# Attention scores issued for all four strips at once, their maxima in one operation, and the next slot's rows transposed ahead of the scores

## The chip, the cores and the metric

The kernel runs on one core of one Trainium2 chip. The metric is the device time of one execution in microseconds (us). A core has TensorE (PE; its weight loads are shown apart as PEld), VectorE (DVE), ScalarE (ACT), GpSimd (POOL) and SyncE (SP), which run side by side and meet through semaphores.

## The reference

The input `x` is 32 images of 128 rows by 256 features; `ctx` has the same shape. Five attention blocks with 16 heads of 16 features follow each other, with norms, a feed-forward part and a mixture of experts between them:

```
scores = jnp.einsum('bqhd,bkhd->bhqk', q, k)
scores = jnp.where(mask == 0, jnp.float32(-1e+20), scores)
attn = jax.nn.softmax(scores / jnp.sqrt(jnp.float32(EMBED)), axis=-1)
out = jnp.einsum('bhqk,bkhd->bqhd', attn, v).reshape(B, S, E)
attention = out @ w_out + b_out
x = layernorm(attention + query, g1, beta1)
ff = jax.nn.relu(x @ w_ff1 + b_ff1) @ w_ff2 + b_ff2
```

That is block 0 (keys masked). Block 1 has no mask, block 2 a causal mask on x itself, block 3 no mask and a router behind it; then come 8 experts with the best 2 taken for each row; block 4 has a window mask, a gate and an RMS norm.

## The kernel before, in words

**Stages.** Blocks 0 to 3 (here called layers) run as 128 slots, each for one image and one layer: 8 iterations of 16 slots. Slots 0 to 3 of an iteration are layer 0 of its four images, 4 to 7 layer 1, 8 to 11 layer 2, 12 to 15 layer 3. This first stage fills the span from 0 to about 1530 us. The experts follow (71 tiles of rows), and then the last stage: 32 slots, one for each image, of layer 4, from about 2130 us to the end.

**A slot.** Every engine has a program of its own in a fixed order that is written out by hand. In one slot the engines work on several slots' parts at once: `now` is the slot, `nxt` the one behind it, `prev` the one before it, `ff` two and `rk_` three before it. TensorE's usual order is: `scores(now)`, `xt(nxt)` (rows of the next slot transposed into the bank `ps_xv`), `av(prev)` (probabilities times values, 64 small matmuls), `maxima_t(now)` (the transpose of the maxima, which waits for VectorE), `project_v(nxt)` and `project_qk(nxt)`, `scores_t(now)` and `wo(prev)`.

**Scores twice.** `scores` makes bfloat16 scores of all 16 heads in the four PSUM banks of `ps_s`, one bank for each strip g of 32 partitions. VectorE takes the row maxima of them (`maxima`). `scores_t` then makes the exact scores, transposed, in the same four banks, with the maxima taken off, and ScalarE's `exps` reads bank after bank, so that a slot's `scores` must wait until the slot before has no exponential left to read from the bank. Four counts of `probs_ready` belong to a slot, one for each bank. A masked layer has a 512 column matmul into each bank ahead (`masked`).

**Exceptions.** In slots 3 to 6 (`ff_behind`) the output matmuls of layer 0's feed-forward part (`ff_output`) stand between `scores` and `maxima_t`. In slots 15, 0, 1 and 2 the router's matmuls stand behind `scores`, in slot 7 the `rank` matmuls.

VectorE's order in a slot is `maxima(now)`, the norm's statistics (`norm_stats`), `normalise(prev)` (a reciprocal and a product, `oT`), `norm_apply`, `vz_evac(nxt)`, `qk_lo(nxt)` and the sum with the residual. In slots 3 to 6 two norms stand ahead of `normalise(prev)`. GpSimd makes `qbd` (the queries spread out by head, `expand`) once ScalarE has brought q and k out of PSUM. The last stage has the same functions in an order of its own (`run_c`), with a gate, a mean and the gathers of the experts' rows in each slot.

Of the kernel before, what the change touches and what calls it, by code (L numbers as in the profile page):

```python
# [8 lines left out]
BF16 = mybir.dt.bfloat16  # L9
I32 = mybir.dt.int32  # L10
U32 = mybir.dt.uint32
ALU = mybir.AluOpType
ACT = mybir.ActivationFunctionType
AX_X = mybir.AxisListType.X

P = 128
# [12 lines left out]
TPI = LAYERS * NS  # L29
# [13 lines left out]
ROWS = 32  # L43
PAIR = ROWS // HD
BANKS = P // ROWS
SLOTS = H // BANKS
# [33 lines left out]
def program(nc, a, out, ctx):  # L80
# [9 lines left out]
    def wait(eng, s, value):  # L90

        if isinstance(value, int) and value <= 0:
            return
        eng.wait_ge(s, value)

    def wait_apart(eng, sem_, value):


        wait(eng, sem_, value)
        if not isinstance(value, int):  # L100
            eng.sem_inc(waits_met, 1)
# [7 lines left out]
    ps_s = psum("ps_scores", [4, 512])  # L109
# [59 lines left out]
    qbd = [cv([KC, PAIR, P]) for _ in range(2)]  # L169
# [36 lines left out]
    qT, kT = sb("qT", [KC, P]), [sb(f"kT{i}", [KC, P]) for i in range(2)]  # L206
# [12 lines left out]
    mb = sb("mb", [P], BF16)  # L219
# [10 lines left out]
    one_b = sb("one_b", [1], BF16)  # L230
# [85 lines left out]
    scores_ready = sem("scores_ready")  # L316
# [307 lines left out]
    def _(pe):  # L624
# [105 lines left out]
        def masked(n, g, w, x_):  # L730
            mm(ps_s[:, g, :].rearrange("p (h k) -> p h k", h=SLOTS), w, x_.unsqueeze(1).to_broadcast([P, SLOTS, P]),  # L731
               start=True, stop=False)

        def scores(n):

            t, l, p = n["t"], n["l"], n["p"]
            mask = LAYER[l]["mask"]
            wait(pe, qk_sb, t + 1)
            wait(pe, qbd_ready, t + 1)
            if l == 0:  # L740
                wait(pe, kmask_ready, n["j"] * NS + n["s"] + 1)
            for half in range(2):
                wait(pe, probs_ready, 4 * (t - 1) + 2 * half + 2)
                strips = range(2 * half, 2 * half + 2)
                for g in strips:
                    if mask == "keys":
                        masked(n, g, one_b[:].to_broadcast([P, P]), kmask[n["s"]])
                    elif mask is not None:
                        masked(n, g, ident_b[:], mask[:])
                for u in range(SLOTS):  # L750
                    c, e = u // PAIR, u % PAIR
                    for g in strips:
                        at_strip = slice(ROWS * g, ROWS * (g + 1))
                        q_ = qbd[p][at_strip, c, e, :].bitcast(BF16).rearrange("p (k two) -> p two k", two=2)[:, 1, :]
                        k_ = kT[p][at_strip, 0 if l == 4 else c, :].bitcast(BF16).rearrange("p (k two) -> p two k", two=2)[:, 1, :]
                        last = mm(ps_s[:, g, P * u:P * (u + 1)], q_, k_, start=mask is None and u == 0,  # L756
                                  stop=u == SLOTS - 1, tile_position=(ROWS * g, 0))
                last.then_inc(scores_ready, 1)

        def scores_t(n):  # L760

# [119 lines left out]
        def run(i, tau, t, first, last):  # L881
            at_ = parts(i, tau, first, last)
            now, prev, ff, rk_, nxt = at_(0), at_(-1), at_(-2), at_(-3), at_(1)
            ranked = routed(at_, 8)

            u_of = lambda n: n["j"] * 2 * NS + (0 if n["l"] == 0 else NS) + n["s"]
            ff_behind = rk_["ok"] and rk_["l"] == 0

            def w_free():

                wait(pe, ln_step, 5 * (prev["t"] - 1) + 1)
                if ff_behind:
                    wait(pe, ffln_step, 5 * (rk_["j"] * NS + rk_["s"]) + 1)
                if rk_["ok"] and rk_["l"] == 3:
                    wait(pe, rt_lg, rk_["j"] * NS + rk_["s"] + 1)
                if ranked:
                    wait(pe, rt2_step, RT2 * ranked["j"] + 2)

            if first and tau == 0:
                pe.wait_ge(ld_const, 32)  # L900
                pe.wait_ge(consts_ready, 1)
                xt(now)
                project_v(now, True)
                project_qk(now)
            if now["ok"]:
                scores(now)
            if rk_["ok"] and rk_["l"] == 3:
                if first and rk_["s"] == 0:
                    pe.wait_ge(ld_router, 16 * 2)
                router(rk_, u_of(rk_), tail=not ff["ok"])  # L910
            if ranked:
                rank(ranked, ff["t"] if ff["ok"] else NT - 1)
            if ff_behind:

                ff_output(rk_)
                now["ffwait"] = rk_["j"] * NS + rk_["s"] + 1
                maxima_t(now)
                av(prev)
                if ff["l"] == 0:
                    fxt(ff, 2)  # L920
                scores_t(now)
                xt(nxt)
                wo(prev, False, w_free)
                project_v(nxt, first and nxt["s"] == 0)
                project_qk(nxt)
            else:
                if nxt["ok"]:
                    xt(nxt)
                if prev["ok"]:
                    av(prev)  # L930
                if now["ok"]:
                    maxima_t(now)
                if nxt["ok"]:
                    project_v(nxt, first and nxt["s"] == 0 and nxt["l"] > 0)
                    project_qk(nxt)
                if now["ok"]:
                    scores_t(now)
                if ff["ok"] and ff["l"] == 0:
                    fxt(ff, 3)
                if prev["ok"]:  # L940
                    wo(prev, first and tau - 1 == 0, w_free)
                if ff["ok"] and ff["l"] == 3:
                    fxt(ff, 3 if nxt["ok"] else 0)
            if ff["ok"] and ff["l"] == 0:
                ff_hidden(ff, u_of(ff))
# [303 lines left out]
    def _(dve):  # L1249
# [71 lines left out]

        def maxima(n):
            t = n["t"]
            for half in range(2):
                wait(dve, scores_ready, 2 * t + half + 1)
                last = V.tensor_reduce(mb[:].rearrange("p (g r) -> p g r", g=BANKS)[:, 2 * half:2 * half + 2, 0:SLOTS],  # L1326
                                       ps_s[:, 2 * half:2 * half + 2, :].rearrange("p g (h k) -> p g h k", h=SLOTS),
                                       AX_X, ALU.max, negate=True)
            last.then_inc(maxima_ready, 1)

        def normalise(n):

# [362 lines left out]
    def _(pool):  # L1695
# [28 lines left out]

        def mask_row(n):
            wait_apart(pool, mask_loaded[n["s"]], 16 * (n["j"] + 1))
            wait_apart(pool, scores_ready, 2 * (n["t"] - TPI + 1))
            G.tensor_scalar(kmask[n["s"]][0:1, :], kmi[n["s"]][0:1, :], 0.0, NEG, ALU.is_equal, ALU.mult).then_inc(kmask_ready, 1)

        def root(kind, step, value, done):  # L1730
# [165 lines left out]
```

## Time and profile before

| | before |
|---|---|
| median of 3 runs | 2612.47 us |
| lowest and highest | 2605.62 and 2615.38 us |
| the profiled execution, its own time | 2615.38 us |
| its span | 2613.5 us |
| its mean granted TensorE clock | 0.965 |

The profile is of one execution, which is the slowest of the three. Its time is 1.9 us over its span and 2.9 us over the median. In a row of the profile, "[0.36 <-ACT pt_all L1120]" says that the engine was idle for 0.36 us ahead of the row and what released it. A row of the timeline merges equal instructions: x8 is eight of them, and its second number is the time from the first one's start to the last one's end. The granted clock is given in parts of full speed.

### The profile page before, as it was taken

The numbers are of one execution on the slowest core, as the hardware profiler recorded it, in microseconds if no ns is written. First come the engines' busy times: TensorE is split into PE (matmuls) and PEld (weight loads), VectorE is DVE, ScalarE is ACT, GpSimd is POOL, SyncE is SP. The second block draws the span as 40 slices with busy tenths as digits, with TensorE's granted clock in tenths as the row PEclk, the third lists the DMA queues.
The fourth block names the chain that finished last, engine by engine and source line by source line (L and its number), as shares of the span: only waits on it lengthen the run. The fifth ranks groups of instructions, "written<-read, shape, count | busy, mean of one in ns | idle before, by whom it ended". The sixth has DMA issues, their size and how long they took to land. (4 is left out here: it accounts for less than half of the span.)

```text
span 2613.5 us, 78679 instructions
## 1 busy us (share of the span) xinstructions
PE 2343.6 (90%) x29712; PEld 1922.1 (74%) x29713; DVE 1579.9 (60%) x3628; ACT 1050.1 (40%) x2612; POOL 917.6 (35%) x1158
## 2 busy tenths in 40 slices
PE   6899899899899899899899977999999968888897
PEld 4777677777677677677677766999999946666665
DVE  4676676676676676676676663111111138888887
ACT  2344344244343344343343334555555523333332
POOL 3344354354354354354453443000000024444442
PEclk9999999999999999999999998999999979999998
DMA  9200000000000000000000006111111111111110
GB/s 216 79 3 26 2 20 25 2 20 24 2 21 24 6 19 22 6 19 22 7 18 6 10 34 216 42 36 36 36 36 36 36 47 42 46 44 46 40 46 21
DMA packets 84506, 93.92 MB, mean 36 GB/s; under 512 B 23296, under 2 KB 75680, under 8 KB 84128
## 3 DMA queue, kind: packets, MB, share of 16 engines
q1 hardware_dynamic: 74432, 63.00, 8.1%
q0 software_dynamic: 9440, 27.29, 3.3%
q8 instruction: 192, 3.15, 0.5%
q14 instruction: 58, 0.48, 0.1%
q10 hardware_dynamic: 384, 0.01, 0.0%
HBM read 62.21 MB, written 28.05 MB: 35 GB/s over the span
## 5 line engine op out<-in xcount | busy, mean ns | idle before, releaser
L1326 DVE TENSOR_REDUCE mb<-ps_scores 128x8 bf16<-128x1024 f32 x320 | 377.3, 1219 | 97.2 <-PE ps_scores L756 94.9
L1709 POOL TENSOR_TENSOR qbd_all<-qT,consts 128x512 fp32r<-128x512 f32 x160 | 168.9, 1055 | 721.0 <-ACT kT L1106 319.5
L1335 DVE RECIPROCAL rs<-ps_o 128x256 f32<-128x256 f32 x160 | 280.7, 1754 | 45.5 <-PE ps_o L811 42.3
L1120 ACT ACTIVATE pt_all<-ps_scores 128x512 f32<-128x512 f32 x512 | 264.0, 604 | 79.4 <-PE ps_scores L784 79.4
L964 PEld LDWEIGHTS ps_scores<-tiles,w_now 128*128 128x128 f32 x2272 | 266.1, 193 | 5.7 <-ACT w_now L1191 1.3
L964 PE MATMUL ps_scores<-tiles,w_now 128*128 128x128 f32 x2272 | 266.7, 276 | 1.5 <-ACT w_now L1191 0.9
L974 PE MATMUL ps_w<-arena,tiles 128*128 x1136 | 257.0, 379 | 2.5 <-ACT tiles L1199 2.5
L1199 ACT ACTIVATE tiles<-ps_scores,b1s 128x128 f32<-128x128 f32 x568 | 154.2, 383 | 233.1 <-PE ps_w L974 230.9
L1815 POOL DMA_INDIRECT arena<-sorted_y,pidx x64 | 62.9, 983 | 495.0 <-DMA sorted_y<-tiles 478.4
L974 PEld LDWEIGHTS ps_w<-arena,tiles 128*128 128x128 f32 x1136 | 210.3, 190 | 28.6 <-issue 2.9
L1732 POOL TENSOR_TENSOR rstd<-ve,neghalf 128x1 f32<-128x1 f32 x192 | 106.1, 553 | 353.4 <-DVE ve L1346 291.6
L824 PE MATMUL ps_w<-arena,oT 128*128 128x256 f32 x512 | 147.8, 412 | 49.1 <-DVE oT L1337 49.1
L811 PE MATMUL ps_o<-pt_all,vz 128*32 128x128 f32 x5120 | 178.4, 281 | 0.0
L811 PE MATMUL ps_o<-pt_all,onz 128*32 128x128 f32 x5120 | 175.5, 279 | 0.0
L756 PEld LDWEIGHTS ps_scores<-kT,qbd_all 32*128 32x128 bf16 x2560 | 68.8, 94 | 142.8 <-issue 107.1
L1113 ACT COPY mT<-ps_qk 128x128 bf16<-128x128 bf16 x160 | 42.4, 265 | 325.0 <-PE ps_qk L796 325.0
L1570 DVE TENSOR_TENSOR tiles<-ps_w,tiles 128x256 f32<-128x256 f32 x71 | 30.1, 425 | 230.0 <-PE ps_w L974 230.0
L1716 POOL TENSOR_TENSOR lower<-lower,consts 128x512 fp32r<-128x512 f32 x160 | 166.6, 1042 | 3.2 <-DVE lower L1308 1.5
L1087 ACT ACTIVATE xT<-ps_xv,cols_all 128x128 f32<-128x128 f32 x256 | 103.1, 453 | 153.5 <-PE ps_xv L630 153.1
L811 PEld LDWEIGHTS ps_o<-pt_all,vz 128*32 128x32 f32 x5120 | 133.5, 112 | 31.3 <-issue 30.7
L1109 ACT ACTIVATE qT<-ps_qk,cols_all 128x128 fp32r<-128x128 f32 x192 | 59.9, 363 | 237.2 <-PE ps_qk L726 158.0
L756 PE MATMUL ps_scores<-kT,qbd_all 32*128 32x128 bf16 x2560 | 119.3, 219 | 37.7 <-POOL qbd_all L1709 17.0
(235 smaller groups left out, 4882.2 us busy)
## 6 DMA issues: line engine op xcount, KB each, us to landing
tiles<-sorted_x SPq DMA_DIRECT2D x72, 128.0 KB, 2.0
sorted_y<-tiles SPq DMA_DIRECT2D x71, 128.0 KB, 1.7
cin<-in_ctx SPq DMA_DIRECT2D x48, 128.0 KB, 2.1
w_experts<-in_L_xattn_e_w SPq DMA_DIRECT2D x6, 1024.0 KB, 12.3
arena<-in_L_xattn_e_w POOLq DMA_DIRECT2D x12, 384.0 KB, 3.9
x_scratch<-x2b_all SPq DMA_DIRECT2D x32, 128.0 KB, 1.7
arena<-x_scratch SPq DMA_DIRECT2D x32, 128.0 KB, 2.0
out<-arena SPq DMA_DIRECT2D x32, 128.0 KB, 2.3
```

The source lines that it names most:

```text
L756: last = mm(ps_s[:, g, P * u:P * (u + 1)], q_, k_, start=mask is None and u == 0, stop=u == SLOTS - 1, tile_position=(ROWS * g, 0))
L811: last = mm(ps_o[32 * q:32 * q + 32, 2 * kind + c, :], w, pt[:, SLOTS * q + PAIR * c + par, :], start=par == 0, stop=par == 1, tile_positi ...
L824: last = mm(ps_w[:, 0:D], oT[:, c, :], w[:, c, :], start=c == 0, stop=c == KC - 1)
L964: last = mm(ps_s[:, 2 * par + j // 4, P * (j % 4):P * (j % 4 + 1)], w1_now[:, par, c, P * j:P * (j + 1)], xgT[par][:, c, :], start=c == 0, ...
L974: last = mm(ps_w[:, 0:D], gT[:, j, :], w2f[:, bass.ds(e * (FC * D) + j * D, D)], start=j == 0, stop=j == FC - 1)
L1120: nc.scalar.activation(pt[:, 4 * g:4 * g + 4, :].rearrange("p h q -> p (h q)"), ps_s[:, g, :], ACT.Exp, bias=bias, scale=LAYER[l]["scale"] ...
L1199: last = nc.scalar.activation(gT[:, j, :], ps_s[:, 2 * par + j // 4, P * (j % 4):P * (j % 4 + 1)], ACT.Gelu, bias=b1s[par][:, j:j + 1])
L1326: last = V.tensor_reduce(mb[:].rearrange("p (g r) -> p g r", g=BANKS)[:, 2 * half:2 * half + 2, 0:SLOTS], ps_s[:, 2 * half:2 * half + 2, : ...
L1335: V.reciprocal(rs[:], ps_o[:, 2:4, :]).then_inc(recip_ready, 1)
L1709: G.tensor_tensor(qbd[p].bitcast(F32R), qT[:].unsqueeze(2).to_broadcast([P, KC, PAIR, P]), hmask.unsqueeze(1).unsqueeze(3).to_broadcast([P ...
L1716: G.tensor_tensor(qbd_lo.bitcast(F32R), qT_lo.unsqueeze(2).to_broadcast([P, KC, PAIR, P]), hmask.unsqueeze(1).unsqueeze(3).to_broadcast([P ...
L1732: G.tensor_tensor(rstd[kind][:], ve[kind][:], neghalf[:], ALU.pow).then_inc(done, 1)
```

## The change

In `scores`, the two halves (two strips each, each behind its own wait on the exponentials of the slot before) become one pass over four strips, behind a wait on all four exponentials. In `maxima`, two reductions of 128 x 1024 elements become one of 128 x 2048. `scores_ready` counts one for each slot and not two, and GpSimd's `mask_row` waits by the new count, for a slot 15 slots back. In `run`, `xt(nxt)` goes ahead of `scores(now)` where neither `ff_behind` nor the router stands in the slot: in slots 7 to 14. Slots 15 and 0 to 6 keep their order, and so does the last stage, which has the new `scores` and `maxima` all the same.

```diff
@@ def scores
-            for half in range(2):
-                wait(pe, probs_ready, 4 * (t - 1) + 2 * half + 2)
-                strips = range(2 * half, 2 * half + 2)
+            wait(pe, probs_ready, 4 * t)
+            strips = range(BANKS)
+            for g in strips:
+                if mask == "keys":
+                    masked(n, g, one_b[:].to_broadcast([P, P]), kmask[n["s"]])
+                elif mask is not None:
+                    masked(n, g, ident_b[:], mask[:])
+            for u in range(SLOTS):
+                c, e = u // PAIR, u % PAIR
                 for g in strips:
...
-                last.then_inc(scores_ready, 1)
+            last.then_inc(scores_ready, 1)
@@ def run (TensorE)
+            rows_first = nxt["ok"] and not ff_behind and not (rk_["ok"] and rk_["l"] == 3)
+            if rows_first:
+                xt(nxt)
             if now["ok"]:
                 scores(now)
...
-                if nxt["ok"]:
+                if nxt["ok"] and not rows_first:
                     xt(nxt)
@@ def maxima
-            for half in range(2):
-                wait(dve, scores_ready, 2 * t + half + 1)
-                last = V.tensor_reduce(mb[:].rearrange("p (g r) -> p g r", g=BANKS)[:, 2 * half:2 * half + 2, 0:SLOTS],
...
-            last.then_inc(maxima_ready, 1)
+            wait(dve, scores_ready, t + 1)
+            V.tensor_reduce(mb[:].rearrange("p (g r) -> p g r", g=BANKS)[:, :, 0:SLOTS],
+                            ps_s[:].rearrange("p g (h k) -> p g h k", h=SLOTS), AX_X, ALU.max, negate=True).then_inc(maxima_ready, 1)
@@ def mask_row
-            wait_apart(pool, scores_ready, 2 * (n["t"] - TPI + 1))
+            wait_apart(pool, scores_ready, n["t"] - TPI + 1)
```

TensorE's program in a causal slot (layer 2) of the loop, before. `ps_scores` is `ps_s`; the waits of a row are in brackets; the row of `xn` is `xt(nxt)` and the last two are the start of `av(prev)`.

```order
L731 MATMUL ps_scores<-causal_b,ident_b 128x512 [waits probs_ready]
L731 MATMUL ps_scores<-causal_b,ident_b 128x512
L756 MATMUL ps_scores<-kT,qbd_all 128x128 x8
L731 MATMUL ps_scores<-causal_b,ident_b 128x512 [waits probs_ready]
L731 MATMUL ps_scores<-causal_b,ident_b 128x512
L756 MATMUL ps_scores<-kT,qbd_all 128x128 x8
L630 MATMUL ps_xv<-consts,xn 128x128 [waits fxt_sb,ln_step]
L630 MATMUL ps_xv<-consts,xn 128x128
L811 MATMUL ps_o<-pt_all,vz 32x128 [waits ot_ready,vz_ready,probs_ready]
L811 MATMUL ps_o<-pt_all,vz 32x128 x15
```

And with the change, at the same place (the lines behind the first edit are numbered one less):

```order
L630 MATMUL ps_xv<-consts,xn 128x128 [waits fxt_sb,ln_step]
L630 MATMUL ps_xv<-consts,xn 128x128
L731 MATMUL ps_scores<-causal_b,ident_b 128x512 [waits probs_ready]
L731 MATMUL ps_scores<-causal_b,ident_b 128x512 x3
L755 MATMUL ps_scores<-kT,qbd_all 128x128 x16
L810 MATMUL ps_o<-pt_all,vz 32x128 [waits ot_ready,vz_ready,probs_ready]
L810 MATMUL ps_o<-pt_all,vz 32x128 x15
```

The transposes stand ahead of the wait on the exponentials, the four mask matmuls follow each other, and then the sixteen score matmuls; nothing but `av(prev)` is left between the scores and the transpose of the maxima.

TensorE's program in slot 7 (layer 1, no mask; the L874 and L876 rows are `rank`), before:

```order
L756 MATMUL ps_scores<-kT,qbd_all 128x128 [waits probs_ready]
L756 MATMUL ps_scores<-kT,qbd_all 128x128 x7
L94 REGISTER_ALU
L94 ISA [waits rt_step]
L874 MATMUL ps_w<-route_all,consts 128x40 [waits ln_step]
L876 MATMUL ps_w<-route_all,one_f 128x32
L876 MATMUL ps_w<-route_all,one_f 128x24
L876 MATMUL ps_w<-route_all,one_f 128x16
L876 MATMUL ps_w<-route_all,one_f 128x8
L630 MATMUL ps_xv<-consts,xn 128x128 [waits fxt_sb,ln_step,vz_ready]
L630 MATMUL ps_xv<-consts,xn 128x128
```

And with the change:

```order
L94 REGISTER_ALU [waits vz_ready]
L630 MATMUL ps_xv<-consts,xn 128x128 [waits fxt_sb,ln_step]
L630 MATMUL ps_xv<-consts,xn 128x128
L94 REGISTER_ALU [waits qbd_ready,qk_sb]
L755 MATMUL ps_scores<-kT,qbd_all 128x128 [waits probs_ready]
L755 MATMUL ps_scores<-kT,qbd_all 128x128 x15
L94 REGISTER_ALU
L94 REGISTER_ALU [waits rt_step]
L873 MATMUL ps_w<-route_all,consts 128x40 [waits ln_step]
```

The transposes now stand ahead of the waits on `qk_sb` and `qbd_ready` as well, and `rank` follows the scores alone.

## Rows read from the trace of the kernel before

**Rows 1.** The page: busy time, share of the span and instructions of each engine.
```profile
PE 2343.6 (90%) x29712; PEld 1922.1 (74%) x29713; DVE 1579.9 (60%) x3628; ACT 1050.1 (40%) x2612; POOL 917.6 (35%) x1158
```

**Rows 2.** A stretch: length, busy PE, PEld, DVE, ACT, POOL, clock, DMA share, GB/s.
```profile
752.00:944.00 192.00, 174.54 (x2613) 139.82 (x2613) 135.06 (x297) 75.45 (x194) 85.42 (x108) 0.98 0.05 16
```

**Rows 3.** TensorE's longest wait, 702 to 894 us: total us, times, longest.
```profile
PE ps_w L824 <- DVE oT L1337: 6.0, 4, 1.8
```

**Rows 4.** Timeline, slot 10 (causal): start us, us, engine, line, operation.
```profile
723.27 1.03 PE L731 MATMUL ps_scores<-ident_b,causal_b 128*128 128x512 bf16 x4
724.23 0.39 PE L777 MATMUL ps_scores<-qbd_all,kT 32*128 32x256 f32 x4
725.04 0.41 PE L784 MATMUL ps_scores<-mT,ecol_b 32*128 32x128 bf16 x16
725.38 1.13 PE L824 MATMUL ps_w<-arena,oT 128*128 128x256 f32 x4
...
728.14 0.40 PE L756 MATMUL ps_scores<-kT,qbd_all 32*128 32x128 bf16 x8
728.47 0.44 PE L630 MATMUL ps_xv<-consts,xn 128*128 128x128 f32 x2
728.83 1.08 PE L811 MATMUL ps_o<-pt_all,vz 128*32 128x128 f32 x32
729.73 1.06 PE L811 MATMUL ps_o<-pt_all,onz 128*32 128x128 f32 x32
730.72 0.23 PE L796 MATMUL ps_qk<-ident_b,mb 128*128 128x128 bf16 x1
...
725.48 2.06 ACT L1120 ACTIVATE pt_all<-ps_scores 128x512 f32<-128x512 f32 x4 [0.86 <-PE ps_scores L784]
727.60 2.35 DVE L1326 TENSOR_REDUCE mb<-ps_scores 128x8 bf16<-128x1024 f32 x2 [0.53 <-PE ps_scores L756]
```

**Rows 5.** Timeline, slot 13 (no mask).
```profile
754.31 0.41 PE L784 MATMUL ps_scores<-mT,ecol_b 32*128 32x128 bf16 x16
...
756.86 0.40 PE L756 MATMUL ps_scores<-kT,qbd_all 32*128 32x128 bf16 x8 [0.36 <-ACT pt_all L1120]
...
759.45 0.23 PE L796 MATMUL ps_qk<-ident_b,mb 128*128 128x128 bf16 x1
```

**Rows 6.** Timeline, slot 2 (keys masked, router behind the scores).
```profile
610.06 0.60 PE L731 MATMUL ps_scores<-x2b_all,one_b 128*128 128x512 bf16 x2 [0.21 <-ACT pt_all L1120]
610.60 0.40 PE L756 MATMUL ps_scores<-kT,qbd_all 32*128 32x128 bf16 x8
```

**Rows 7.** Timeline, slot 4 (feed-forward output behind the scores).
```profile
640.09 0.43 PE L756 MATMUL ps_scores<-kT,qbd_all 32*128 32x128 bf16 x16
640.54 2.35 DVE L1326 TENSOR_REDUCE mb<-ps_scores 128x8 bf16<-128x1024 f32 x2 [1.00 <-PE ps_scores L756]
```

**Rows 8.** Timeline, slot 7 (rank behind the scores).
```profile
692.35 0.72 PE L756 MATMUL ps_scores<-kT,qbd_all 32*128 32x128 bf16 x16 [2.04 <-POOL qbd_all L1709]
...
695.75 1.94 PE L811 MATMUL ps_o<-pt_all,vz 128*32 128x128 f32 x32
697.46 1.86 PE L811 MATMUL ps_o<-pt_all,onz 128*32 128x128 f32 x32
```

**Rows 9.** Timeline, a slot of the last stage.
```profile
2214.59 2.36 DVE L1326 TENSOR_REDUCE mb<-ps_scores 128x8 bf16<-128x1024 f32 x2
...
2217.01 0.23 PE L796 MATMUL ps_qk<-ident_b,mb 128*128 128x128 bf16 x1 [0.93 <-DVE mb L1326]
```

**Rows 10.** Groups of VectorE's reductions: busy us, mean ns of one.
```profile
L1326 DVE TENSOR_REDUCE mb<-ps_scores 128x8 bf16<-128x1024 f32 x320 | 377.3, 1219 | 97.2 <-PE ps_scores L756 94.9 <-issue 2.1
...
L1425 DVE TENSOR_REDUCE posf<-route_all 128x8 f32<-128x64 f32 x8 | 1.8, 220 | 1.0 <-DVE route_all L1423 1.0
```

**Rows 11.** First and last stretch of low clock, attention stage; columns of rows 2.
```profile
303.00:306.00 3.00, 2.83 (x7) 2.30 (x8) 0.46 (x2) 1.20 (x3) 0.00 (x0) 0.53 0.00 0
...
1461.00:1464.00 3.00, 3.00 (x45) 2.53 (x48) 2.03 (x6) 0.81 (x2) 2.63 (x4) 0.50 0.02 5
```

More of the change, by code:

```diff
@@ L741, in scores @@
                 wait(pe, kmask_ready, n["j"] * NS + n["s"] + 1)
-            for half in range(2):
-                wait(pe, probs_ready, 4 * (t - 1) + 2 * half + 2)
-                strips = range(2 * half, 2 * half + 2)
-                for g in strips:
[L746 to L757, printed above, removed]
-                last.then_inc(scores_ready, 1)
+            wait(pe, probs_ready, 4 * t)
[7 more added lines that the diff above has]
+                c, e = u // PAIR, u % PAIR
+                for g in strips:
+                    at_strip = slice(ROWS * g, ROWS * (g + 1))
+                    q_ = qbd[p][at_strip, c, e, :].bitcast(BF16).rearrange("p (k two) -> p two k", two=2)[:, 1, :]
+                    k_ = kT[p][at_strip, 0 if l == 4 else c, :].bitcast(BF16).rearrange("p (k two) -> p two k", two=2)[:, 1, :]
+                    last = mm(ps_s[:, g, P * u:P * (u + 1)], q_, k_, start=mask is None and u == 0,
+                              stop=u == SLOTS - 1, tile_position=(ROWS * g, 0))
+            last.then_inc(scores_ready, 1)
         def scores_t(n):
@@ L1323, in maxima @@
             t = n["t"]
-            for half in range(2):
-                wait(dve, scores_ready, 2 * t + half + 1)
-                last = V.tensor_reduce(mb[:].rearrange("p (g r) -> p g r", g=BANKS)[:, 2 * half:2 * half + 2, 0:SLOTS],
-                                       ps_s[:, 2 * half:2 * half + 2, :].rearrange("p g (h k) -> p g h k", h=SLOTS),
-                                       AX_X, ALU.max, negate=True)
-            last.then_inc(maxima_ready, 1)
+            wait(dve, scores_ready, t + 1)
+            V.tensor_reduce(mb[:].rearrange("p (g r) -> p g r", g=BANKS)[:, :, 0:SLOTS],
+                            ps_s[:].rearrange("p g (h k) -> p g h k", h=SLOTS), AX_X, ALU.max, negate=True).then_inc(maxima_ready, 1)
         def normalise(n):
```

## The prediction, made before the changed kernel ran

> **What bounds the kernel now.** First the page's busy line [rows 1]: TensorE is busy for 90% of the span, VectorE for 60%. Then a stretch [rows 2]: in one iteration of 16 slots (192 us) TensorE is busy for 174.5 us and VectorE for 135. The experts, some 600 us between these stages, call neither changed function. So most slots are TensorE's own program with hardly a gap in it. TensorE's waits say where the gaps are [rows 3]: of one iteration, 6.0 us are for `oT`, in slots 3 to 6, where VectorE's norms are the bound. For the exponentials it waits little (0.36 in the row of an unmasked slot [rows 5]). Last the timeline of single slots, since what a change is worth differs by slot.
>
> In slot 10 (causal) [rows 4] `scores_t` ends at 725.45, the four exponentials at 727.54. Between them TensorE does `wo` until 726.51 and the first half of the scores, for which two exponentials are enough. The second half ends at 728.54. `xt` and `av` follow, and the transpose of the maxima starts at 730.72, at once behind `av`. VectorE's two reductions had ended at 729.95: they were hidden. The reader should see two covers here: the first half of the scores lies under exponentials 3 and 4, and VectorE's first reduction lies under the second half.
>
> **The change, part by part.**
>
> *Scores behind all four exponentials.* A release takes about 0.06 us: the second half's score matmuls began at 728.14, which is 0.60 behind the last exponential [rows 4], and two masks take 0.54 of that (610.06 to 610.60 [rows 6]). Four masks take 0.96 up to the next matmul, and sixteen strip matmuls of this form 0.41 [rows 4]. So in a causal slot the scores end at 727.54 + 0.06 + 0.96 + 0.41 = 728.97, 0.43 later than before. Without a mask the second half began at 756.86 [rows 5]; sixteen matmuls from there end at 757.27, where eight ended at 757.26: no loss. With the keys' mask [rows 6] they end at 610.06 + 0.96 + 0.41 = 611.43 against 611.00, 0.43 later.
>
> *Rows transposed first.* In slots 7 to 14 `xt` (0.36 us from its start to the next matmul [rows 4]) moves into the wait for the exponentials. It fills a part of a gap that the change itself opens: `wo` ends at 726.51, `xt` then ends near 726.9, and TensorE stands for 0.7 until 727.60. Its own waits are met: the norm that it reads is applied, and `vz_evac` is done, in the slot before. Behind it on TensorE is only `scores`, which waits anyway. ScalarE brings the rows out earlier, which nobody waited for. No DMA is moved: the loads that wait for `xt` belong to layer 0, and GpSimd's `mask_row` waits for a slot 15 back.
>
> *One reduction.* No row shows one of 2048 elements. By the slope between the rows of 64 and 1024 elements, (1219 - 220) / 960 = 1.04 ns for each element [rows 10], it takes 1219 + 1024 x 1.04 = 2.29 us. The two of before took 2.35 together [rows 4]: that is the upper bound, 2.36 with nothing saved. The fixed part of one, 220 - 64 x 1.04 = 0.15 us, gives the lower, 2.21. I take the slope, 2.29. The Trainium skill, "VectorE: DVE Perf Modes", section on the TRN2 errata, gives 120 cycles and one for each element for a PSUM source at 0.96 GHz; that would be an estimate of 2.26 us for 2048 elements and 1.19 for 1024. The row of 1219 ns agrees within 3%, and by the page's figure the total below would be some 3 us less.
>
> *What that does to the path.* The reduction starts 0.05 behind the last score, and the transpose of the maxima 0.06 behind the reduction (2216.95 to 2217.01 [rows 9]). Causal slots 9 to 11: 728.97 + 0.05 + 2.29 + 0.06 = 731.37 against 730.72, a loss of 0.65 each. `av`, 1.9 us, now ends 0.5 before it: the reduction has become what TensorE waits for. Unmasked slots 12 to 14: 757.27 + 2.40 = 759.67 against 759.45 [rows 5], 0.22 each. Behind this transpose the projections, `scores_t`, and so the next exponentials wait. VectorE's later work moves back too, `oT` by up to 731.31 - 729.95 = 1.4 us; TensorE waited for `oT` in 4 slots of 16 [rows 3], none of them these, and I take what the others have in hand to be enough, since `scores_t` and the projections, some 4 us, lie between the transpose and `wo`.
>
> Slots 0 to 2: router, `xt` and `av` behind the scores take 2.9 us, more than the reduction, so only the 0.43 counts, three times. Slot 15 has the router and no mask: 0. Slots 4 to 6 are VectorE's: the reduction began 0.45 behind the first score [rows 7] and now begins at 0.43 + 0.05, and is 0.06 shorter: -0.03 each. Slot 3 loses 0.1 and slot 8, where VectorE is late with the router's weights, gains 0.06: these five give about -0.1. In slot 7 TensorE stands for 2.04 us for `qbd` [rows 8] and `xt` fits in it whole: -0.36.
>
> Sum for an iteration: 1.95 + 0.66 + 1.29 - 0.1 - 0.36 = 3.4 us, 27 us for eight. Last stage: VectorE is the bound, TensorE waits 0.93 for it [rows 9], so the scores' delay is hidden and each slot gains 0.07: -2 for 32. Together **+25 us**. The profiled execution took 2615.4, so 2640; against the median, which is 2.9 lower, 2637. I take **2640**.
>
> If the reduction takes 2.36, the roughly 112 places where it is on the path (10 in an iteration, 32 in the last stage) give 8 us more; at 2.21, 9 less: 2631 to 2648. If four masks and sixteen score matmuls overlap less than these rows say, the bound is two halves with nothing between them, 0.94 each, which is 0.5 more in six slots: 2664.
>
> **The rivals.**
>
> *A. Slot 7's low clock goes.* In this stage the granted clock falls eleven times to about half, the level of 1.2 GHz (the first and the last [rows 11]): eight times in slot 7, in seven of the eight iterations, once in a slot 6 and twice in a slot 15. In slot 7 it is behind a gap of 2 us in which TensorE did nothing [rows 8]. The two parts of `av` are then 1.71 apart [rows 8] and not 0.90 [rows 4], so a fall costs at least 1.6 us over both. `xt` shortens that gap by 0.4. If this is enough to keep the clock, 7 x 1.6 = 11 us come back: 2629. With some of the losses smaller it could end near 2620. Against it: 1.6 us of the gap stay.
>
> *B. More falls.* The change puts gaps of 0.7 and 0.5 us into slots 9 to 14, and 1 us into 0 to 2, where there were nearly none. If three more slots in each iteration fall, 24 x 1.6 = 38 us are added: 2678. For it: two falls were in a slot 15, whose gaps were short. Against it: 88% of such a slot's time stays busy, and slots 4 to 6, with gaps for `oT` of up to 1.8 us [rows 3], kept the clock but once. The Trainium skill, "TensorE: Matmul & The Clock Gate", section "A second HAM failure mode: psum-queue depth-cycling", says that short idle times between groups of matmuls can be enough for the clock to swing between its levels; by that this rival would be the likeliest and the time near 2678. The trace agrees with it in part: gaps of 2 us mostly had a fall behind them, those of 0.36 in unmasked slots [rows 5] hardly ever.
>
> *C. Faster.* The one mechanism on that side is the reduction's length: if an instruction's cost were mostly fixed, a double one would take far less than 2.29. With 112 places on the path, it breaks even at 2.29 - 25 / 112 = 2.07 us, and is 0.5% faster from 1.95; at 1.8 the time would be 2585. Against it: two rows a factor of 16 apart in size lie on a line with 0.15 us fixed [rows 10].
>
> *D. No change that can be told.* If TensorE's projections could run while the reduction does, nothing would be lost; the order shows that they stand behind the transpose. Or the keys' slots lose nothing and the causal ones half: then +12, 2627.
>
> **How the numbers follow.** The sum as worked out, 2627 to 2655: 0.55. A with smaller losses, and D: 0.21, two thirds of it within 0.5%. B: 0.18. C: 0.04. Something else: 0.02. A measurement of this kernel can tell about 0.5%, 13 us, from no change: 2599 to 2626. Slower 0.80, same 0.15, faster 0.05. The range for 8 in 10 leaves out C, the far end of B and some of D: 2619 to 2665.
>
> **What would show it.** Right, if VectorE has 160 reductions of about 2290 ns; if in slots 9 to 14 a wait of TensorE for `mb` stands ahead of the transpose, 0.3 to 0.6 us, and one for `pt_all` of 0.6 ahead of the scores; if causal slots go from 10.2 to 10.9 us, unmasked ones from 8.8 to 9.0, keys' slots from 9.2 to 9.6; if slots 4 to 6 and the last stage stay as they are. Wrong, if the reduction is off the slope, if stretches of low clock multiply or leave slot 7, or if slots 12 to 14 lose as much as 9 to 11.

## The result and the profile after

The changed kernel takes 2642.3 us (median of 4 runs, 2637.6 to 2645.8) beside 2613.9 for the kernel before on the same chip: 1.0106 times as long, 95% interval 1.0076 to 1.0136. The profiled run took 2645.8, its span is 2643.9 against 2613.5, and the mean clock is 0.965 in both. Its page answers to [rows 1] with a smaller share for TensorE:

```profile
PE 2283.6 (86%) x29712; PEld 1901.5 (72%) x29713; DVE 1576.2 (60%) x3468; ACT 1044.9 (40%) x2612; POOL 917.9 (35%) x1158
...
L1328 DVE TENSOR_REDUCE mb<-ps_scores 128x16 bf16<-128x2048 f32 x160 | 366.4, 2290 | 195.8 <-PE ps_scores L755 193.7
```

The longer span explains only one of the four points. The rest is busy time, 60 us less for the same instructions: a slot's sixteen strip matmuls now follow each other in 0.41 us, where twice eight took 0.40 each. Those matmuls, before and after (busy us, then mean ns of one):

```profile
L756 PE MATMUL ps_scores<-kT,qbd_all 32*128 32x128 bf16 x2560 | 119.3, 219 | 37.7 <-POOL qbd_all L1709 17.0 <-ACT pt_all L1120 14.0 <-issue 5.4
L755 PE MATMUL ps_scores<-kT,qbd_all 32*128 32x128 bf16 x2560 | 66.0, 218 | 42.8 <-ACT pt_all L1123 28.4 <-POOL qbd_all L1709 11.0 <-issue 3.4
```

So TensorE is busy for 53 us less there, and the kernel is slower all the same. VectorE has 160 instructions fewer, and the new reduction takes 2290 ns on the mean, the slope's 2.29. The waits of TensorE over the whole span, first before, then after (total us, times, longest):

```profile
PE ps_w L824 <- DVE oT L1337: 50.9, 35, 2.3
PE ps_qk L796 <- DVE mb L1326: 29.9, 28, 1.7
...
PE ps_qk L845 <- DVE lower L1310: 17.2, 12, 1.8
...
PE ps_scores L756 <- ACT pt_all L1120: 14.0, 34, 0.6
```

```profile
PE ps_scores L731 <- ACT pt_all L1123: 66.7, 86, 2.3
PE ps_w L823 <- DVE oT L1337: 54.2, 35, 2.3
PE ps_qk L795 <- DVE mb L1328: 52.9, 78, 2.4
...
PE ps_scores L755 <- ACT pt_all L1123: 28.4, 32, 1.0
...
PE ps_qk L844 <- DVE lower L1313: 13.1, 12, 1.1
```

The wait for the exponentials (`pt_all`) is now the longest of all, and the wait for the maxima (`mb`) has 50 places more. A causal slot shows both. This is slot 10 after, to be read beside [rows 4], as a timeline of TensorE, then ScalarE, then VectorE:

```profile
736.61 1.13 PE L823 MATMUL ps_w<-arena,oT 128*128 128x256 f32 x4
737.58 0.38 PE L630 MATMUL ps_xv<-consts,xn 128*128 128x128 f32 x2
738.82 1.04 PE L731 MATMUL ps_scores<-causal_b,ident_b 128*128 128x512 bf16 x4 [0.86 <-ACT pt_all L1123]
739.79 0.41 PE L755 MATMUL ps_scores<-kT,qbd_all 32*128 32x128 bf16 x16
...
741.02 1.06 PE L810 MATMUL ps_o<-pt_all,onz 128*32 128x128 f32 x32
742.60 0.23 PE L795 MATMUL ps_qk<-ident_b,mb 128*128 128x128 bf16 x1 [0.52 <-DVE mb L1328]
...
736.70 2.07 ACT L1123 ACTIVATE pt_all<-ps_scores 128x512 f32<-128x512 f32 x4 [0.85 <-PE ps_scores L783]
...
740.25 2.29 DVE L1328 TENSOR_REDUCE mb<-ps_scores 128x16 bf16<-128x2048 f32 x1 [1.96 <-PE ps_scores L755]
```

The last exponential ends at 738.77, the masks start 0.05 behind it, the scores end at 740.20, the reduction at 742.54, and the transpose comes 0.06 later. From the start of the exponentials to the transpose that is 5.90; in [rows 4] it was 5.24, and the 0.66 more are the 0.65 of the sum. Neither the wait nor the reduction is covered now. In an unmasked slot (compare [rows 5]) the same two waits stand:

```profile
778.90 0.41 PE L755 MATMUL ps_scores<-kT,qbd_all 32*128 32x128 bf16 x16 [0.87 <-ACT pt_all L1123]
...
781.71 0.23 PE L795 MATMUL ps_qk<-ident_b,mb 128*128 128x128 bf16 x1 [0.52 <-DVE mb L1328]
```

### The profile page after: what moved, and what is told of

It is laid out like the page before. It is cut to its first block and busy times, and to the rows that moved or that the text cites. A ratio compares the mean times of both kernels' runs of the same rounds, so it can differ in the third digit from the quotient of the medians.

```text
span 2643.9 us, 78057 instructions
## 1 busy us (share of the span) xinstructions
PE 2283.6 (86%) x29712; PEld 1901.5 (72%) x29713; DVE 1576.2 (60%) x3468; ACT 1044.9 (40%) x2612; POOL 917.9 (35%) x1158
## 5 line engine op out<-in xcount | busy, mean ns | idle before, releaser
L1328 DVE TENSOR_REDUCE mb<-ps_scores 128x16 bf16<-128x2048 f32 x160 | 366.4, 2290 | 195.8 <-PE ps_scores L755 193.7
L1194 ACT COPY w_now<-w_experts 128x2048 f32 x72 | 139.9, 1945 | 21.6 <-DMA arena<-in_L_xattn_e_w 21.4
L810 PEld LDWEIGHTS ps_o<-pt_all,onz 128*32 128x32 f32 x5120 | 146.3, 112 | 0.4
L823 PEld LDWEIGHTS ps_w<-arena,oT 128*128 128x128 f32 x512 | 87.5, 190 | 76.5 <-issue 44.4
```

The costliest lines, as they stand in the source:

```text
L810: last = mm(ps_o[32 * q:32 * q + 32, 2 * kind + c, :], w, pt[:, SLOTS * q + PAIR * c + par, :], start=par == 0, stop=par == 1, tile_positi ...
L823: last = mm(ps_w[:, 0:D], oT[:, c, :], w[:, c, :], start=c == 0, stop=c == KC - 1)
L1194: nc.scalar.copy(w1_now[:, par].rearrange("p c n -> p (c n)"), w1f[:, bass.ds(e * (KC * FF), KC * FF)]).then_inc(w1_copied, 1)
```

## The whole stage, slot by slot

The first stage is 8 iterations of 16 slots. Each slot is taken from the transpose of the maxima before it to its own, and summed over the stage (with the falls of the clock that lie in it). The kernel before takes 1516.7 us from the first to the last of these; the table has what each version adds, in us, worked out from its trace. "Sum" is the row's own sum.

| version | 0-2 | 3-4 | 5-6 | 7-8 | 9-11 | 12-14 | 15 | sum |
|---|---|---|---|---|---|---|---|---|
| predicted for the change | +10.3 | about 0 | about 0 | -2.9 | +15.6 | +5.3 | 0 | +27 |
| the change | +8.3 | +3.0 | -4.0 | -7.1 | +16.9 | +7.1 | -2.1 | +22 |
| without the rows first | +11.1 | +4.4 | -2.6 | +0.9 | +16.9 | +7.0 | -2.1 | +36 |
| the wait alone | +23.4 | -0.1 | 0.0 | -4.5 | +21.4 | +7.7 | +0.3 | +48 |
| one reduction alone | +1.1 | +7.9 | +1.3 | -9.6 | +5.7 | +6.1 | -2.1 | +10 |
| rows first alone | -2.6 | +2.9 | -1.6 | -10.0 | -8.8 | -8.8 | -1.4 | -30 |
| rows and one reduction | -3.3 | +6.2 | +0.6 | -9.3 | +5.7 | +6.0 | +0.9 | +7 |
| rows and the wait | +23.7 | +0.5 | +3.4 | -4.6 | +12.5 | +7.7 | -2.1 | +41 |
| the change, two masks early | -2.0 | +2.7 | -2.5 | -2.1 | +6.0 | +8.5 | +3.8 | +15 |
| the change, two reductions | +9.1 | +3.1 | +4.1 | -11.0 | +18.4 | +8.5 | -2.1 | +30 |

Part of every column outside 9-14 is where falls of the clock happen to lie, 1.5 to 2 us each (below). Columns 9-11 and 12-14 had no fall in any version and are the clean ones. Where the text names the time of one slot, it is the median of its eight iterations.

## The experiments

**Rows first alone**, the kernel before with the third edit only:

```
+            rows_first = nxt["ok"] and not ff_behind and not (rk_["ok"] and rk_["l"] == 3)
+            if rows_first:
+                xt(nxt)
             if now["ok"]:
                 scores(now)
```

> Halves and two reductions as before; only the next slot's rows go ahead of the scores in slots 7 to 14. Theory of the lost covers (the loss lies in the wait for four exponentials and in the reduction that starts behind the last score): nothing is lost here; causal slots stay at 10.22 us, unmasked slots 12 to 14 gain 0.2 to 0.3 each (av starts 0.3 earlier), slot 7 gains 0.36 and some of its low clock: about 9 us faster than before or a little more, 2603. Rival, that the new place of the transposes is what costs: slower than before, 2620 to 2640.

Measured 2589.8, ratio 0.9887 (0.9870 to 0.9903), and on another chip 2586.0, ratio 0.9890 (0.9873 to 0.9908): faster than both kernels, and by more than expected. Causal slots, which were to stay as they were, fell from 10.22 to 9.85, and unmasked ones from 8.82 to 8.45, the whole of `xt`. One of its causal slots, TensorE, ScalarE and VectorE:

```profile
712.07 1.13 PE L824 MATMUL ps_w<-arena,oT 128*128 128x256 f32 x4
713.04 0.38 PE L630 MATMUL ps_xv<-consts,xn 128*128 128x128 f32 x2
713.32 0.60 PE L731 MATMUL ps_scores<-causal_b,ident_b 128*128 128x512 bf16 x2
...
714.29 0.60 PE L731 MATMUL ps_scores<-causal_b,ident_b 128*128 128x512 bf16 x2
...
715.16 1.08 PE L811 MATMUL ps_o<-pt_all,vz 128*32 128x128 f32 x32
716.06 1.06 PE L811 MATMUL ps_o<-pt_all,onz 128*32 128x128 f32 x32
717.05 0.23 PE L796 MATMUL ps_qk<-ident_b,mb 128*128 128x128 bf16 x1
...
712.17 2.06 ACT L1124 ACTIVATE pt_all<-ps_scores 128x512 f32<-128x512 f32 x4 [0.86 <-PE ps_scores L784]
...
714.30 2.36 DVE L1330 TENSOR_REDUCE mb<-ps_scores 128x8 bf16<-128x1024 f32 x2 [0.54 <-PE ps_scores L756]
```

The first mask starts 1.15 behind the exponentials' start and the third 2.12. In the kernel before, which had no `xt` there, they started at 1.14 and 2.12 as well:

```profile
726.62 0.60 PE L731 MATMUL ps_scores<-causal_b,ident_b 128*128 128x512 bf16 x2
...
727.60 0.60 PE L731 MATMUL ps_scores<-causal_b,ident_b 128*128 128x512 bf16 x2
```

So the halves keep the exponentials' pace, not TensorE's. Ahead of the first half TensorE had about 0.27 us with nothing to do, just the room of `xt` (0.28 from its start to the next matmul), and no wait was printed there. The transpose comes at once behind `av`, and the reductions' end is still covered, though by less: 714.30 + 2.36 = 716.66, 0.39 ahead of it (0.77 in [rows 4]).

**Scores and reduction without the rows**, the changed kernel with `rows_first = False`.

> The changed kernel with the transposes in their old place in every slot. Lost covers: the reduction is what TensorE waits for in slots 9 to 14, so the order of the transposes is worth nothing there, and slot 7 is 0.36 us longer in each iteration: 3 us slower than the changed kernel, 2645, more by some falls of the clock in slot 7. Rival, that the transposes' new place costs: faster than the changed kernel.

2646.8, ratio 1.0105 (1.0088 to 1.0122), which the times cannot tell from the change. With the two others in place the rows are worth nothing in slots 9 to 14 (10.94 and 9.11 with and without them). What they had gained is `xt` out of the path between scores and transpose, and on that path the reduction is now longer. What is left of them lies in slots 7 and 8 (+0.9 for -7.1 in the table), and falls of the clock are part of that. The traced run took 2657.4, the slowest of its four (from 2643.5), so its sum of +36 overstates what the times show.

**The wait alone**, the kernel before with both halves behind all four exponentials, and **one reduction alone**:

```
-                wait(pe, probs_ready, 4 * (t - 1) + 2 * half + 2)
+                wait(pe, probs_ready, 4 * t)
```

```
-            for half in range(2):
-                wait(dve, scores_ready, 2 * t + half + 1)
-                last = V.tensor_reduce(...)
+            wait(dve, scores_ready, 2 * t + 2)
+            V.tensor_reduce(...).then_inc(maxima_ready, 1)
```

> The kernel before, but both halves of the scores wait for all four exponentials of the slot before; two reductions, old order. Lost covers: masked slots outside 3 to 6 lose the first half's 0.94 us, unmasked ones at most 0.1: 6 us for an iteration, 48 in all, 2660. It is more than the whole change, since here the masks and strips still alternate. If the wait for the exponentials costs little (rival: all of the loss is the reduction's): under 10 us.

> The kernel before with one reduction of 2048 elements behind both halves, nothing else. Lost covers: causal slots lose 0.2 us, unmasked 12 to 14 0.2, keys' slots nothing, slots 4 to 6 and the last stage gain 0.03 to 0.07: 1.3 us for an iteration, 8 us in all, 2622. Rival, that all of the loss is the reduction's: 2640.

The wait alone: 2662.7, ratio 1.0175 (1.0158 to 1.0192), in all as expected; causal slots take 11.1, since two halves now follow each other uncovered, 0.94 each, where the merged scores take 1.38. But unmasked slots take 9.15 for 8.82, a loss of 0.33 where at most 0.1 was expected. Their scores end no later (2.56 behind the exponentials' start for 2.52 before), but the first reduction starts 0.76 later and the second ends 0.77 later, behind `av`: the wait alone takes the first reduction's cover away. The reduction alone: 2643.3, ratio 1.0103 (1.0085 to 1.0121); that I expected at 2622 is a miss. Causal and unmasked slots took 10.49 and 9.09, 0.27 more each, against my 0.2. What I had left out is 7.9 us in slots 3 and 4 (below). The traced run was the fastest of its four (2630.5); what else the others, up to 2649.1, lost is not seen.

**The rows with one reduction, and the rows with the wait.** The first version's edit together with each of the two others.

> The kernel before with next slot's rows ahead of the scores and one reduction, but the scores in two halves with their two waits (2 and 4 exponentials). Rows alone came to 2589.8, one reduction alone to 2643.3. Theory of spent slack: with the rows ahead, TensorE reaches the transpose of the maxima about when two reductions end (0.02 behind av in slot 11 of rows alone), so every 0.1 us that VectorE ends later is paid in full, and the one reduction in place of two is worth as much as the rows gave: slots 9 to 11 at 10.49 and 12 to 14 at 9.09, as with the reduction alone, with or without rows; only slot 7 and 8 keep about 0.5 of their gain, so 2638, in 2630 to 2645. Rival, the edits' prices simply add: 2643.3 - 27.8 = 2615.5, slots 9 to 11 at 10.12.

> The kernel before with next slot's rows ahead of the scores and both halves of the scores behind all four exponentials, two reductions. The wait alone came to 2662.7, slots 9 to 11 at 11.10 and 12 to 14 at 9.15. Theory of spent slack: behind the wait two reductions of 1.17 follow their halves, the second ends about 1.2 behind the last score while av and rows take 2.3, so TensorE is the bound and the rows are worth their 0.36 in each slot that has them, until the second reduction's end (1.3 behind the scores against av's 1.9) is reached, which it is not: slots 9 to 11 at 10.75, 12 to 14 at 8.80, slot 7 1 us shorter; 2662.7 - 8 x (6 x 0.36 + 1) = 2637, in 2630 to 2645. Rival, the rows are worth nothing behind a wait: 2655 to 2663. So rows with the wait alone would cost as much as the whole change, and rows with the reduction alone too: the two costs of the change do not add to it.

2632.2, ratio 1.0085 (1.0064 to 1.0106), and 2649.6, ratio 1.0146 (1.0126 to 1.0166). With the rows and one reduction the slots came as expected, 10.49 and 9.09. Against the rows alone (0.989) the reduction costs 2.0% and the wait 2.6%, both together, as in the change, 2.2%. Prices that add would have given 4.6%. Each of the two spends the slack that the rows first had opened, and the second finds it spent; the merged scores then make the wait cheaper (slots 1 and 2 take 9.6 in the change, 10.07 with halves and the wait alone). Slots 13 and 14 have no masks and so show it without the merge: over the 8.45 of the rows alone, the reduction costs 0.64, the wait 0.70 and both 0.66. In a causal slot the slack was 0.39, not the 0.02 of the expectation: the one reduction ends 0.91 later than the two, and 0.57 of that reached the transpose. The rows with the wait missed, outside the range of 2630 to 2645: behind the wait, unmasked slots kept 9.15 and did not fall to 8.80, and slots 7 and 8 gained no more than with the wait alone (-4.6 and -4.5 in the table). The unmasked slots have no masks, so the halves are short (sixteen matmuls in 0.41), and nearly all of both reductions stands behind them.

**Two masks early.** The changed kernel, its masks of strips 0 and 1 behind two exponentials:

```
-            wait(pe, probs_ready, 4 * t)
+            wait(pe, probs_ready, 4 * t - 2)
             for g in strips:
+                if g == 2:
+                    wait(pe, probs_ready, 4 * t)
```

> The changed kernel, but with the masks of strips 0 and 1 behind two exponentials and those of strips 2 and 3 behind four; the sixteen score matmuls and the one reduction stay as they are. It gives the first two masks' cover back and nothing else. By my sum: in keys and causal slots the scores end at the last exponential + 0.06 + 0.54 + 0.41, 0.43 earlier than in the changed kernel; slots 0 to 2 at 9.2, slots 9 to 11 at 10.5, unmasked slots unchanged at 9.1: 8 x 6 x 0.43 = 21 us back, 2621, in 2615 to 2628. Rival, TensorE's queue stands at the wait for four in any case and the sixteen matmuls start cold behind it, so no more than half comes back: 2632 or more.

```profile
724.15 0.61 PE L731 MATMUL ps_scores<-causal_b,ident_b 128*128 128x512 bf16 x2
725.13 0.60 PE L731 MATMUL ps_scores<-causal_b,ident_b 128*128 128x512 bf16 x2 [0.37 <-ACT pt_all L1125]
725.66 0.41 PE L757 MATMUL ps_scores<-kT,qbd_all 32*128 32x128 bf16 x16
...
728.47 0.23 PE L797 MATMUL ps_qk<-ident_b,mb 128*128 128x128 bf16 x1 [0.52 <-DVE mb L1330]
```

The masked slots came as expected, 10.50 for 10.94 and 9.19 for 9.62, and unmasked ones took 9.19 for 9.11: this is the price of the masks' lost cover, 0.43 in six slots of an iteration, and 0.28 of a causal slot stays with the reduction. The whole, 2631.5 (2619.8 to 2636.6, ratio 1.0055, 1.0035 to 1.0075), gained 0.5% and not the 0.8%, and missed its range of 2615 to 2628. This trace has 15 falls of the clock in the stage where the changed kernel has 11, 64.8 us at the low level against 44.4, and slots 7, 8 and 15 took back 11 us. Its seven runs spread over 17 us, so the trace's count is one draw. The rival named the same time but for another reason, masks that would win back at most half; the slots show that they won back all of it.

**Two reductions behind the one wait.**

```
+            for half in range(2):
+                last = V.tensor_reduce(mb[...][:, 2 * half:2 * half + 2, 0:SLOTS], ps_s[:, 2 * half:2 * half + 2, :]..., negate=True)
```

> The changed kernel, but with the one reduction of 2048 elements issued as two of 1024 behind the same single wait. The size of the instruction alone: two take 2.35 to 2.36 together, one 2.29, so 0.07 more in every slot where TensorE waits for the maxima: slots 9 to 11 at 11.01, 12 to 14 at 9.18; 0.07 x (6 to 10 slots x 8 + 32 in the last stage) = 5.6 to 8 us, 2650; and slot 6 may fall back from 18.09 to 18.8, as VectorE's small operations then meet GpSimd's again, which would be 6 us more, 2655. Rival, joining the reductions as such is worth nothing: 2642 within 0.2%.

2647.0, ratio 1.0121 (1.0097 to 1.0145), not told apart from the change by the times. By the slots it is: 11.00 and 9.17, 0.06 more each, and slot 6 back at 18.83. Joining the instructions as such gains; what loses is that the first reduction starts behind the last score.

**VectorE's copy first.** The changed kernel, with the copy to `vz` ahead of the normalisation to `xn` where the latter goes to the hidden layer:

```
+                vz_first = nxt["ok"] and ff["ok"] and ff["l"] == 0
+                if vz_first:
+                    vz_evac(nxt)
                 if ff["ok"]:
                     norm_apply(0, xn[ff["s"]][:], yb[0][:], ln_step, rstd_ready, ff["t"])
```

> The changed kernel, with VectorE's copy to vz ahead of its normalisation to xn in the slots whose row stream goes to the hidden layer next (four slots of sixteen, only slot 2 with a tight end). In the changed kernel slots 3 and 4 lost 0.18 and 0.49 that I had not predicted; in slot 2 the normalisation took 1.19 us in place of 0.41 beside GpSimd's expansion of q (1.04 us, same start), and TensorE stood 1.35 for vz. Theory, the two collide because the wait moved VectorE's work onto GpSimd's: with vz first (reads PSUM) the pair takes 0.4 less, TensorE's wait in slot 2 falls to about 1.0, and 3 to 5 us come back: 2638. Rival, the transposes behind it need xn and vz both, whichever is last, and the collision only moves: 2642 within 0.3%.

The changed kernel's rows between slots 2 and 3, VectorE, GpSimd and TensorE, and those of this version:

```profile
630.55 1.19 DVE L1350 TENSOR_SCALAR xn<-yb,mv,rstd 128x256 f32<-128x256 f32 x1
630.55 1.04 POOL L1709 TENSOR_TENSOR qbd_all<-qT,consts 128x512 fp32r<-128x512 f32 x1 [0.79 <-ACT kT L1109]
...
631.66 0.48 DVE L1296 COPY vz<-ps_xv 128x128 f32<-128x128 f32 x2
...
632.29 0.41 PE L630 MATMUL ps_xv<-consts,xn 128*128 128x128 f32 x2 [1.35 <-DVE vz L1296]
```

```profile
627.51 0.48 DVE L1296 COPY vz<-ps_xv 128x128 f32<-128x128 f32 x2
627.51 1.04 POOL L1713 TENSOR_TENSOR qbd_all<-qT,consts 128x512 fp32r<-128x512 f32 x1 [0.79 <-ACT kT L1109]
627.90 0.80 DVE L1350 TENSOR_SCALAR xn<-yb,mv,rstd 128x256 f32<-128x256 f32 x1
...
628.76 0.44 PE L630 MATMUL ps_xv<-consts,xn 128*128 128x128 f32 x2 [0.86 <-DVE xn L1350]
```

TensorE's wait fell by 0.49, and slot 3 took 13.62 for 14.08; slot 4 kept its 16.7. 2636.8, ratio 1.0090 (1.0067 to 1.0114), which the times alone cannot tell from the change.

**Looking for the best version.** The rows first with the exponentials' wait in the last stage only, and that with one reduction in slots 4 to 7; the rows alone ran again beside the second.

> The rows alone (2589.8), and in the last stage, and there alone, both halves of the scores behind all four exponentials. In the run with that wait everywhere the last stage took 437.9 us from its first to its last transpose of the maxima against 447.7 of the kernel before, with 5 falls of the clock in place of 13. Theory, the wait shifts TensorE's idle time in that stage so that the clock stays up: the last stage at 438 to 440 and 2581. Rival, the number of falls in that stage is chance from run to run: 2588 to 2592, the last stage at 446 to 449.

> The rows first, in the last stage the scores behind four exponentials, and one reduction in slots 4 to 7 only (the cross layer without a mask, where VectorE is the bound and no reduction lies under masks). With rows and last wait alone 2582.7. One reduction everywhere took slot 6 from 18.82 to 18.17, where two small operations of VectorE took 1.05 together in place of 1.45 beside GpSimd's expansion. Theory: that shift comes from the reduction in slots 4 to 6 and slot 6 goes to 18.2, 8 x 0.65 = 5 us: 2577. Rival: the shift needed the lateness that slot 3 hands on (its masked scores with one reduction), then slot 6 stays at 18.8 and the time is 2582, ratio 0.989.

> The rows alone once more, beside the version with the last stage's wait on the same chip, since their ratios could not be told apart (0.9887 and 0.989) though the last stage differed by 9 us in the traces. If 9 us are real the ratio of this one stays at 0.989 and that of the other is 0.983 to 0.986; if the last stage's falls are chance the two are alike.

2582.7, ratio 0.9890 (0.9871 to 0.9908); 2583.0, ratio 0.9886 (0.9868 to 0.9904); the rows alone 2586.0. The three are not told apart. The last stage took 439.3 and 438.6 with 5 falls of the clock each, the rows alone 448.4 (13 falls) and, run again, 443.6 (10). Taken over all traces this is more than chance: in the four versions whose halves stand behind all four exponentials in that stage it took 437.8 to 439.3 with 5 falls each, in the ten other traces 443.3 to 448.7 with 9 to 13. Why the falls become fewer is not shown, and the versions with merged scores, which have the same wait, kept 9 to 13. In the times an effect of some 4 us is too small to be told. Slot 6 stayed at 18.84, the rival's outcome. So the third edit alone does as well as any, 1.1% faster than before.

## Why the prediction was right, and where it was not

**The exponentials' wait.** Right: 0.43 for masked slots (keys: 9.19 to 9.62), and the two-masks version took exactly this back. In unmasked slots the scores end no later, as predicted, but there the wait and the one reduction are two names for one loss: the wait alone costs 0.33, the reduction alone 0.27 and both 0.29, since either puts both reductions' length behind the scores. The sum charged it to the reduction only, and came out near because it charged it once.

**The reduction.** Right: 2.29 on the mean, as the slope said. By the Trainium skill ("VectorE: DVE Perf Modes", the section on the TRN2 errata) the estimate was 2.26; the measured value lies between that and the two of before. The 112 places that I allowed were too many: TensorE waits for the maxima in 78, all 48 of slots 9 to 14, the eight slots 8, three others, and 19 of the last stage's 32, as before. In slots 3 to 6 a longer reduction can be felt only through `oT`.

**Causal and unmasked slots.** Right in mechanism, a little small: +0.72 and +0.29 measured, +0.65 and +0.22 in the sum, 0.07 too little in each of six slots, 3 us in all. Both go by the exponentials' start as predicted (0.66 in slot 10). The other 0.05 or so of a period lie between the transpose and the next exponentials (4.98 before, 5.03 after), a part that I had held constant.

**Rows first.** Right for the changed kernel, that it is worth nothing in slots 9 to 14. But my reading was that it fills part of a gap "that the change itself opens". The runs show a gap that had been there before, worth 0.37 in six slots and more in slots 7 and 8. I took a row with no printed wait for a busy engine.

**Slots 3 and 4: missed.** "These five give about -0.1" was wrong in both directions (and its own terms come to -0.05). Slots 3 and 4 lost 3.0 us in the trace and, taken by medians, 0.67 an iteration. Two causes: the normalisation that ran beside GpSimd (0.46, regained with the copy first), and the reduction of slot 3, which costs slot 4 0.49. That is 0.28 more than was lost; what slot 3 gained in return is not traced. Slot 3 and the start of slot 4, before and after:

```profile
814.08 0.59 PE L731 MATMUL ps_scores<-x2b_all,one_b 128*128 128x512 bf16 x2
815.05 2.35 DVE L1326 TENSOR_REDUCE mb<-ps_scores 128x8 bf16<-128x1024 f32 x2 [1.43 <-PE ps_scores L756]
...
824.43 1.12 PE L824 MATMUL ps_w<-arena,oT 128*128 128x256 f32 x4 [1.08 <-DVE oT L1337]
```

```profile
829.43 1.03 PE L731 MATMUL ps_scores<-x2b_all,one_b 128*128 128x512 bf16 x4
830.85 2.29 DVE L1328 TENSOR_REDUCE mb<-ps_scores 128x16 bf16<-128x2048 f32 x1 [1.88 <-PE ps_scores L755]
...
839.85 1.13 PE L823 MATMUL ps_w<-arena,oT 128*128 128x256 f32 x4 [1.57 <-DVE oT L1337]
```

The reduction starts 1.42 behind the first mask and not 0.97. It is 0.06 shorter, so it ends 0.39 later. VectorE is the bound there, and TensorE waits 0.49 more for `oT` in slot 4; with one reduction alone slot 4 takes the same 16.75. My rule for VectorE's slots came from an unmasked row [rows 7], and slot 3 has the keys' mask.

**Slot 6: missed, to the good.** It fell from 18.82 to 18.09. TensorE's wait for `lower` fell from 1.77 to 1.09 in six of the eight iterations, and that is nearly all of it. `lower` stands behind the router's small operations on VectorE. Slot 6 of an iteration before, then of one after:

```profile
672.26 1.04 POOL L1709 TENSOR_TENSOR qbd_all<-qT,consts 128x512 fp32r<-128x512 f32 x1 [7.24 <-ACT kT L1106]
672.43 0.91 DVE L1384 TENSOR_TENSOR route_all<-route_all,idx 128x32 f32<-128x32 f32 x1
...
673.49 0.54 DVE L1399 TENSOR_TENSOR route_all<-route_all 128x32 f32<-128x32 f32 x1
```

```profile
879.10 0.19 DVE L1384 TENSOR_TENSOR route_all<-route_all,idx 128x32 f32<-128x32 f32 x1
879.21 1.04 POOL L1709 TENSOR_TENSOR qbd_all<-qT,consts 128x512 fp32r<-128x512 f32 x1 [7.24 <-ACT kT L1109]
879.44 0.85 DVE L1399 TENSOR_TENSOR route_all<-route_all 128x32 f32<-128x32 f32 x1
```

Begun 0.11 ahead of GpSimd's instruction the first takes 0.19, begun 0.17 behind it 0.91, and this gives 0.4 of the gain. The other 0.27 is idle time between two smaller operations of the same chain (L1397 and L1381, begun 0.58 apart before and 0.31 after), whose cause stays open. With two reductions, all else as in the change, slot 6 was back at 18.83: 0.07 of VectorE's time is enough to turn it. One reduction in slots 4 to 7 only left it at 18.84, so the later reduction of slot 3 belongs to it.

**Slot 7 and rival A.** I gave slot 7 -2.9 us and rival A, that its low clock goes, 11 more. Slots 7 and 8 gained 7.1: three of eight iterations have no fall in them (before, one), while two have 10.2 us of it in place of 3.4 to 6.8. In size a third of rival A came true, beside the forecast. Its mechanism, that `xt` in the gap keeps the clock, is not shown: one reduction alone, with `xt` in its old place, had four iterations without a fall there. **Rival B** did not come true: 11 falls before, 11 after, though the gaps of 0.5 and 0.9 us stand in every slot from 9 to 14. Three of the eleven are now in a slot 1, where there was none. By the section of the Trainium skill that I had named for it ("TensorE: Matmul & The Clock Gate", "A second HAM failure mode: psum-queue depth-cycling") the clock could swing on such gaps; in slots 9 to 14 of this kernel the granted clock stayed at the level of 2.4 GHz. **C** is ruled out by 2290 ns, and **D** by the slots: the projections stood behind the transpose, and keys' slots lost their 0.43. D's own sum was off too: with no loss in keys' slots and half of it in causal ones, the terms give +7 and not +12.

**The last stage** was to gain 2 and took 447.6 for 447.7 from its first to its last transpose; falls of the clock move more than that. The span grew by 30.4: 22.0 in the first stage, 4.0 between the stages, where nothing was changed, 2.1 ahead of the first transpose and 2.4 behind the last. The rows alone, run twice, had 589.6 and 593.7 between the stages, so those 4 us are no more than one kernel's own scatter. The total was right, then, partly because 27 for 22 in the stage met some 8 us outside it, of which about half is chance; the clean slots, 9 to 14 (24.0 for 20.9), carry the result.

## What to carry to other kernels

A split of a chain in halves is a cover: merge it and the first half's work comes out from under the engine behind it, on every engine of the chain, even where the instruction count falls. Undo the parts of a joint edit one by one: here one of three gained 1.1% and the others took it and 1.1% more, and prices of two that spend the same slack don't add. And look for idle time between two matmuls' starts, not only in printed waits; 0.27 us ahead of the first half were worth 0.37 in a slot.

## What the runs showed of the hardware

- Two VectorE operations with inputs in SBUF stood while GpSimd's expansion ran: the normalisation took 1.19 us (0.41 in the kernel before), the router's comparison 0.91 (0.19 when it began first), and they ended with it (673.34 and 673.30; 631.74 and 631.59). The copy from PSUM beside the same instruction kept 0.48. The Trainium skill, "SBUF — State Buffer", section "Who interferes with whom", says that the two engines share a pair of ports which one instruction holds to its end; these rows agree.
- A stretch at the low clock in slots 7 and 8 cost 1.5 to 2 us. The two slots together took 25.67 after without one and 27.44 with one of 3.4 us; before, 27.85 with one of 3.4 and 29.3 with one of 6.8. Their number and place changed with each version (8 to 16 in the first stage) and between two traces of one kernel too (10 and 8 in the first stage, 13 and 10 in the last). An edit that is worth 10 us by its slots can be lost in them: of the 21 us of the two early masks the times show about half.
- In slots 9 to 14 of all fourteen traces the granted clock never left the level of 2.4 GHz, with gaps of 0.5 and 0.9 us in each of these slots of the changed kernel.
